# Graph network layer: seeds and first-layer evictions in turn on ScalarE, the edge features' low part later on VectorE, and even row counts in three transfers

### Which function is being tuned?

```python
ei = jnp.concatenate([x[src], edge_attr], axis=-1)
core = jnp.maximum(ei @ W1 + b1, 0.0) @ W2 + b2
gate = jax.nn.sigmoid(ei @ Wg + bg)
agg = jax.ops.segment_sum(gate * core, dst, num_segments=x.shape[0])
out = layernorm(agg + x) * gamma + beta
return layernorm(x + out)
```

### What does the change do?

ScalarE's second b2 seed is put between the two first-layer evictions (seed 0, eviction 0, seed 1, eviction 1, where it was seed 0, seed 1, eviction 0, eviction 1). VectorE makes the low part of the next edge features after the hidden low part of this quad, where it was before it. The table is padded so that its last store writes 128 rows and not 106, and each transfer of the last 106 rows of x, sums and output is split in one of 96 and one of 10 rows.

```diff
-    node_table = nc.dram_tensor("node_table", (N, 2 * H), F32).ap()
+    node_table = nc.dram_tensor("node_table", (NT * P, 2 * H), F32).ap()
...
+        def norm_parts(c):
+
+            first = c * P * NR
+            if c < NCHUNKS:
+                return [(slice(0, P), NR, slice(first, first + P * NR))]
+            whole = NREST // 16 * 16
+            return [(slice(0, whole), 1, slice(first, first + whole)), (slice(whole, NREST), 1, slice(first + whole, N))]
...
-                m = min(P, N - t * P)
+
                 sp.wait_ge(table_biased, t + 1)
-                sp.dma_start(node_table[t * P:t * P + m, :], tab_out[0:m, t % TS, :]).then_inc(table_stored[t % TS], 16)
+                sp.dma_start(node_table[t * P:(t + 1) * P, :], tab_out[:, t % TS, :]).then_inc(table_stored[t % TS], 16)
...
                 sp.wait_ge(n_applied, c + 1)
-                sp.dma_start(out[at, :].rearrange("(p r) f -> p r f", r=R), n_sum[0:rows, q, 0:R, :]).then_inc(n_stored[q], 16)
+                for rows, R, at in norm_parts(c):
+                    sp.dma_start(out[at, :].rearrange("(p r) f -> p r f", r=R), n_sum[rows, q, 0:R, :]).then_inc(n_stored[q], 16)
...
-            def seed_core(q, first=False):
-                for half in range(2):
-                    if not first:
-
-                        act.wait_ge(msg_done, q * 2 + (half - 1))
-                    nc.scalar.activation(ps_c[:, half * 2:half * 2 + 2, :], b2_b[:, half * 2:half * 2 + 2, :],
-                                         ACT.Copy).then_inc(c_seeded, 1)
-
-            def hidden_high(q, p):
-                act.wait_ge(h_first, q + 1)
-                nc.scalar.activation(h_hi[:, p, 0], ps_h[:, 0], ACT.Relu).then_inc(hhi_done, 1)
-                act.wait_ge(h_ready, q + 1)
-                nc.scalar.activation(h_hi[:, p, 1], ps_h[:, 1], ACT.Relu).then_inc(hhi_done, 1)
+            def seed_core(q, half, first=False):
+                if not first:
+
+                    act.wait_ge(msg_done, q * 2 + (half - 1))
+                nc.scalar.activation(ps_c[:, half * 2:half * 2 + 2, :], b2_b[:, half * 2:half * 2 + 2, :],
+                                     ACT.Copy).then_inc(c_seeded, 1)
+
+            def hidden_high(q, p, half):
+                act.wait_ge((h_first, h_ready)[half], q + 1)
+                nc.scalar.activation(h_hi[:, p, half], ps_h[:, half], ACT.Relu).then_inc(hhi_done, 1)
...
-                if n >= 1:
-                    seed_core(q - 1, first=n == 1)
                 if n >= 2:
 
                     act.wait_ge(core_ready, q - 1)
-                hidden_high(q, i % 2)
+                for half in range(2):
+                    if n >= 1:
+                        seed_core(q - 1, half, first=n == 1)
+                    hidden_high(q, i % 2, half)
...
+                hidden_low(q, p)
                 if not last:
                     ea_low(q + 1, 1 - p, h, j)
-                hidden_low(q, p)
```

More of the change, by code:

```diff
@@ L353, in load_x @@
             def load_x(c):
-                rows, R, at = norm_rows(c)
-                sp.dma_start(x_rows(c)[0:rows, 0:R, :], x[at, :].rearrange("(p r) f -> p r f", r=R)).then_inc(n_x_loaded[c], 16)
+                for rows, R, at in norm_parts(c):
+                    sp.dma_start(x_rows(c)[rows, 0:R, :], x[at, :].rearrange("(p r) f -> p r f", r=R)).then_inc(n_x_loaded[c], 16)
             def load_sum(c):
-                q, (rows, R, at) = c % NS, norm_rows(c)
+                q = c % NS
                 if c >= NS:
                     sp.wait_ge(n_stored[q], 16 * (c // NS))
-                sp.dma_start(n_sum[0:rows, q, 0:R, :], node_sum[at, :].rearrange("(p r) f -> p r f", r=R)).then_inc(n_loaded[q], 16)
+                for rows, R, at in norm_parts(c):
+                    sp.dma_start(n_sum[rows, q, 0:R, :], node_sum[at, :].rearrange("(p r) f -> p r f", r=R)).then_inc(n_loaded[q], 16)
             def store(c):
-                q, (rows, R, at) = c % NS, norm_rows(c)
+                q = c % NS
                 sp.wait_ge(n_applied, c + 1)
-                sp.dma_start(out[at, :].rearrange("(p r) f -> p r f", r=R), n_sum[0:rows, q, 0:R, :]).then_inc(n_stored[q], 16)
+                for rows, R, at in norm_parts(c):
+                    sp.dma_start(out[at, :].rearrange("(p r) f -> p r f", r=R), n_sum[rows, q, 0:R, :]).then_inc(n_stored[q], 16)
             sp.wait_ge(h_ready, (more + 1) * QUADS - 2 * RING)
@@ L383, in _ @@
             for q in range(NS):
-                sp.wait_ge(n_stored[q], 16 * ((NC + NS - 1 - q) // NS))
+                sp.wait_ge(n_stored[q], 16 * ((NC + NS - 1 - q) // NS + (q == NCHUNKS % NS)))
         @block.scalar
@@ L480, in _ @@
                 q = ps * QUADS + QUADS
-                seed_core(q - 1)
+                for half in range(2):
+                    seed_core(q - 1, half)
                 msg_high(q - 2)
@@ L894, in moments @@
                 q = c % NS
-                dve.wait_ge(n_loaded[q], 16 * (c // NS + 1))
+                dve.wait_ge(n_loaded[q], 16 * (c // NS + len(norm_parts(c))))
                 for r in range(R):
@@ L964, in add_beta @@
                 v = x_rows(c)[0:rows, 0:R, :]
-                dve.wait_ge(n_x_loaded[c], 16)
+                dve.wait_ge(n_x_loaded[c], 16 * len(norm_parts(c)))
                 nc.vector.tensor_tensor(v, v, beta_b[0:rows, None, :].to_broadcast([rows, R, H]), ALU.add).then_inc(n_xb_done, 1)
```

### Where does the old version spend its time?

How to read it: one execution, slowest core, us unless ns; L and a number is a source line. 1 busy time by engine, 2 the same in 40 slices (tenths; PEclk the granted TensorE clock), 3 DMA queues, 4 the chain that set the end, 5 groups by cost and what they waited for, 6 DMA issues and landing times.

```text
span 1494.6 us, 54833 instructions
## 1 busy us (share of the span) xinstructions
PE 1365.2 (91%) x21772; PEld 1316.0 (88%) x21772; DVE 1153.8 (77%) x2065; ACT 1156.4 (77%) x1721; POOL 1037.2 (69%) x912
## 2 busy tenths in 40 slices
PE   6959999999999999999999999999999999999500
PEld 4749999999999999999999999999999999999400
DVE  3536888877888777787878888878887887877797
ACT  2118888888888888888888888888888888888478
POOL 1437777777777777777777777777777777777100
PEclk9979999999999999999999999999999999999755
DMA  8977777777777777777777777777777777778543
GB/s 286 327 236 213 203 200 197 197 198 197 200 198 197 197 197 197 198 198 197 197 198 198 200 198 198 197 198 199 197 196 198 198 199 199 198 199 283 154 150 135
DMA packets 125196, 303.52 MB, mean 203 GB/s; under 512 B 18924, under 2 KB 57286, under 8 KB 125045
## 3 DMA queue, kind: packets, MB, share of 16 engines
q0 software_dynamic: 76640, 227.34, 57.4%
q1 hardware_dynamic: 48229, 75.48, 16.0%
q10 hardware_dynamic: 288, 0.26, 0.1%
HBM read 274.48 MB, written 34.93 MB: 207 GB/s over the span
## 4 chain that ended last, share of the span: by engine, by line
PE 78%; POOL 8%; DVE 5%; issue 4%; DMA 3%; ACT 1%; POOLq 0%; SPq 0%; ACTq 0%; DVEq 0%
PE ps_cb L652 37%; PE ps_sb L644 12%; PE ps_hb L636 9%; PE ps_gb L639 8%; POOL gat L997 7%; PE ps_hb L626 6%; PE ps_hb L552 4%; DMA node_table<-n_sum 1%; DVE n_sum L934 1%; DVE n_sum L921 1%; POOL node_sum L1010 1%; DVE n_bn L897 1%; PE ps_cb L602 1%; DMA gat<-node_table,src_idx 1%; DMA x_raw<-in_xT 1%
## 5 line engine op out<-in xcount | busy, mean ns | idle before, releaser
L997 POOL DMA_INDIRECT gat<-node_table,src_idx x832 | 898.5, 1080 | 273.5 <-issue 252.6
L652 PE MATMUL ps_cb<-w_hi,h_lo 64*128 64x256 f32 x3264 | 494.8, 292 | 2.2 <-DMA gat<-node_table,src_idx 0.8
L652 PE MATMUL ps_cb<-w_hi,h_hi 64*128 64x256 f32 x3264 | 495.7, 291 | 0.0
L652 PE MATMUL ps_cb<-w_lo,h_hi 64*128 64x256 f32 x3264 | 474.7, 278 | 0.0
L644 PE MATMUL ps_sb<-m_hi,sel 64*128 64x256 f32 x1632 | 424.6, 291 | 0.0
L807 DVE TENSOR_TENSOR msg<-ps_cb,gate 128x512 f32<-128x512 f32 x416 | 268.0, 686 | 200.3 <-PE ps_cb L652 195.8
L644 PE MATMUL ps_sb<-m_lo,sel 64*128 64x256 f32 x1632 | 404.1, 278 | 0.0
L419 ACT ACTIVATE ps_cb<-b_b 128x512 f32<-128x512 f32 x416 | 249.3, 602 | 187.4 <-DVE msg L807 178.4
L652 PEld LDWEIGHTS ps_cb<-w_hi,h_lo 64*128 64x128 f32 x3264 | 319.9, 185 | 32.4 <-issue 20.8
L652 PEld LDWEIGHTS ps_cb<-w_lo,h_hi 64*128 64x128 f32 x3264 | 323.1, 185 | 0.0
L652 PEld LDWEIGHTS ps_cb<-w_hi,h_hi 64*128 64x128 f32 x3264 | 321.9, 185 | 0.0
(11 more groups left out here) (107 smaller groups left out, 2897.0 us busy)
## 6 DMA issues: line engine op xcount, KB each, us to landing
ea_raw<-in_eaT SPq DMA_DIRECT2D x138, 192.0 KB
gat<-node_table,src_idx POOLq DMA_INDIRECT x832
node_table<-n_sum SPq DMA_DIRECT2D x48, 256.0 KB, 7.3
n_sum<-node_sum SPq DMA_DIRECT2D x16, 384.0 KB, 3.7
out<-n_sum SPq DMA_DIRECT2D x16, 384.0 KB, 2.5
x_raw<-in_xT SPq DMA_DIRECT2D x6, 896.0 KB, 11.2
node_sum<-in_x SPq DMA_DIRECT2D x6, 896.0 KB
n_x<-in_x SPq DMA_DIRECT2D x8, 384.0 KB, 9.5
```

Of the source, the lines that this page charges most:

```text
L652: return nc.tensor.matmul(ps_c[:, bank * 2 + t, :], a[rows, p, bank, c, t * P:(t + 1) * P], w[rows, c, :], start=False, stop=(k == 11 and ...
L997: nc.gpsimd.indirect_dma_start(gat[:, i, t, :], None, node_table, bass.IndirectOffsetOnAxis(ap=src_idx[:, col:col + 1], axis=0)).then_inc( ...
```

### How fast was the old version?

| what | before |
|---|---|
| median of 3 runs (lowest to highest) | 1495.25 us (1494.97 to 1501.47) |
| the profiled execution: its own time, and the span of its profile | 1496.42 us, 1494.6 us |
| TensorE busy, share of the span | 1365.2 us, 91% |
| VectorE busy | 1153.8 us, 77% |
| ScalarE busy | 1156.4 us, 77% |
| GpSimd busy (issue gaps between instructions not counted) | 1037.2 us, 69% |
| last store of the node table, on the chain that ended last | 93.61 to 101.01 us |
| mean time of a gather on GpSimd, and issue gap before it | 1.080 us, about 0.30 us |

### What happened to the run time?

Change in run time: -1.8%.

The changed kernel takes 1468.03 us (median of 4 runs, 1464.62 to 1469.82) against 1495.11 us before: a ratio of 0.9816 with a 95% interval of 0.9801 to 0.9831, 27 us or 1.8% faster.

What follows compares the result with a forecast made beforehand. The prediction took GpSimd's gathers to bound the edge stage and counted nothing for the engine orders. Transfers alone, 2.3 us at the output and 2.8 at the table, gave 1495.25 - 5.1 = 1490.1 us, range 1484.5 to 1496.0.

Steps and rivals of the forecast that it cites:

- GpSimd as the limit: Edge stage: GpSimd's gathers, 6.15 us for a quad, set the pace, so the new engine orders count nothing.
- The first move: Second layer of the edge stage: both hidden low parts end about 0.1 us earlier, counted as no gain.
- The second seed's delay: Start of the second layer: the second seed ends about 0.5 us later, near 705.65, counted as no loss.
- The transfers: Table's last store and last output store, both on the path: 5.1 us saved in sum.
- the last store of the table: Before the first gather: the 7.40 us store of 106 rows, made even, saves about 2.8 us, all kept.
- The last stores of the output: End of the kernel: the 106-row store of about 2.9 us, split in 96 and 10 rows, saves 2.3 us.
- The way to slower: Second layer: late second seed stalls TensorE 0.1 us beyond slack in 208 quads, 1511 us; chance of slower 0.11.

### Why was the prediction wrong?

**The main cause of the gain** is that VectorE's low part of the hidden layer ends earlier in every quad (four tiles of 128 edges, 208 of them in the edge stage), which closes a hole in TensorE's work. TensorE's program waits for this low part ahead of the last pair of products of the second layer, and behind that pair it transposes the next quad's rows. (These products belong to the quad before and do not read that low part; the transposes behind them overwrite the PSUM bank from which it is made.) Before, the low part ended 5.95 us after the transposes of a quad had begun, and in 177 of 178 quads TensorE's weight loads stood still ahead of the wait, 0.16 us in the mean. Now it ends at 5.77, a hole of over 0.02 us is left in 8 of 176 quads, and the median quad takes 6.02 us instead of 6.17. Over the whole edge stage (first to last gather) that is 1258.9 us against 1278.1, 19.2 of the 27 us. The rest, about 8 us, lies outside it and goes with the transfers. That the gain does not come through GpSimd is shown by leaving out its adds of window sums, which takes it off the path: so run, the kernel before took 1493.46 us with a mean quad of 6.18 us, and the changed kernel 1456.39 us with one of 6.03 us.

**GpSimd as the limit: the step that failed.** The forecast said that GpSimd's gathers set the edge stage's pace, since it went from one instruction to the next with only issue gaps between, and so counted nothing for the new orders. With the window adds taken from GpSimd in the kernel before (66 instructions, 127 us with their gaps) the kernel took 1493.46 us and not 1495.06, and GpSimd, given this room, waited 85 us for free buffers. Two readings of the old trace would have said so. The rows of every quad between 200 and 1300 us had landed before TensorE's transposes took them, 4.0 us before at the median and over 1.6 us in nine quads of ten. And TensorE took up its loads again 0.05 to 0.19 us after the low part's end (in one quad 707.01, then 707.14 us). An engine with no wait in its record can still be one that only just keeps step; who waits for it decides.

**ScalarE's order.** The forecast let the low part end 0.1 us earlier and the second seed 0.5 us later and called it small moves inside a cycle set elsewhere. The first move was sized right: with this order alone the low part ended 0.12 us earlier and the median quad took 0.10 us less. But it was on the path: 208 x 0.10 = 21 us at most, 14.4 us measured (1480.65 us). TensorE waited 8.8 us for gathered rows in this kernel, where it had waited 0.8, so part of the difference was given back there. The second seed's delay started the second layer 0.08 us later, and no loss from it shows: the wait further on, which the earlier low part removed, had covered it.

**VectorE's order.** Alone it made the kernel 52.7 us slower (1547.73 us), in a way that the forecast did not have. It does not move the low part's end when ScalarE's order is the old one. It moves VectorE's other work against the gathers. In the kernel before, of 712 gathers between 200 and 1300 us, 195 took over 1.1 us; each of the 195 had started while VectorE made the selection matrix (119) or the messages' low part (76), and each ended 0.81 to 0.83 us after that instruction's end. In its place with VectorE's order alone, 233 of 682 were long, 150 of them behind the messages' low part, where gathers now began earlier in it and so were stopped for longer (a mean of 1.56 us for a gather begun in it, where it was 1.29). No gather was stopped by the product of core and gate, nor by the hidden low part in this kernel and the one before: these read PSUM and one tensor of SBUF, the others read two tensors of SBUF. The GPSIMD Engine Reference of the Trainium skill (section 1, Specifications) says that GpSimd's SBUF interfaces are shared with VectorE, with contention against VectorE instructions that have two SBUF inputs; the trace agrees in each of these cases. That the price passes through GpSimd is shown: without the window adds this same kernel took 1492.35 us. Why this order makes the gathers meet the low part nearer its start is read from the beat in the trace, and was not tried.

**VectorE's order on top of the other parts** is worth what is left: 1495.1 - 8.4 (transfers alone) - 14.4 (ScalarE's order alone) = 1472.3 us, and the changed kernel takes 1468.0. These 4 us are a difference of medians of different kernels, not a run, and each of the three is known to about 2.4 us either way: that this part gains anything by itself is not shown clear of noise. The low part ends 0.06 us earlier with it, for it no longer has the edge features' low part ahead of it; its second half now waits for ScalarE's second high part.

**What is given back.** The changed kernel's loop needs 6.02 us for a quad: without the window adds TensorE's weight loads are busy for 1099.7 of 1100 us, so this is TensorE's own work. With the adds TensorE now and then waits for rows (15 waits of its matmuls, 8.6 us, and 6 of its loads, 3.4 us), and the mean quad is 6.08 us. Without them the changed kernel took 1456.39 us: 11.6 us of the gain are lost to this.

**The transfers** were in the sum with 5.1 us and gave 8.4 (interval of the ratio 0.9931 to 0.9964, so 5.4 to 10.3 us). The mis-sized term was the last store of the table: 2.8 us were forecast, without a working, and it went from 7.40 to 2.04 us. The last stores of the output, forecast with 2.3 us, are within the 1.6 to 3.2 us by which the stretch behind the last gather became shorter in the changed kernel and in that of the transfers alone. 106 rows moved at 34 to 52 GB/s where whole chunks reach 391 to 413, a twelfth to an eighth. DMA: Bandwidth & Descriptors of the Trainium skill (Why a DMA increments its semaphore by 16 and not by 1) says that a transfer is spread over the largest number of engines up to 16 that divides the outer dimension, which makes 16 for 128 or 96. By that rule 106 rows go over 2, and the ratio is 2/16; the traces agree: while the 106 rows were stored (1491.0 to 1493.5 us) the 16 engines were busy for a share of 0.13, and 0.98 in whole chunks (1484.0 to 1484.8 us).

**The way to slower** that was named, a stall at the second layer for the late seed, did not come: the second layer started 0.08 us later, and the kernel with ScalarE's order alone was faster all the same.

### What carries over to other kernels?

Before an engine is named as the limit, ask how long its result lay ready when the next engine took it: gaps of issue alone between its instructions prove only that it keeps step, and taking a tenth of its work away tests it in one run. An order of VectorE's work has two prices, its place in the chain and the moments at which it stops GpSimd: look for instructions with two SBUF inputs where gathers start, and run each part of a change alone and together, since one that costs 3.5% alone need not cost anything beside the others. Give a transfer on the path a row count that is a multiple of 16, even by padding the target.

### What did the runs show of the hardware?

A gather (a GpSimd indirect transfer of 128 rows of 2 KB) takes 0.95 us. If VectorE is in an instruction with two SBUF inputs when the gather starts, the gather ends 0.82 us after that instruction does (0.81 to 0.83 us in the kernel before), as if it had stood still until then: up to 1.76 us in all with VectorE's order alone, and up to 2.01 us in that kernel without window adds, where one began at the messages' low part's very start. The reverse was not seen: in the kernel before, 119 instructions for the messages' low part started inside a gather, and all took 1.22 or 1.23 us, as the others did. One such case, GpSimd first, then VectorE, timeline of 709 to 715 us:

```profile
712.67 0.95 POOL L997 DMA_INDIRECT gat<-node_table,src_idx  x1 [0.30 <-issue]
713.93 1.48 POOL L997 DMA_INDIRECT gat<-node_table,src_idx  x1 [0.30 <-issue]
```

```profile
713.36 1.22 DVE L811 TENSOR_TENSOR m_lo<-msg,m_hi 128x1024 fp32r<-128x1024 f32 x1
```

The second gather starts at 713.93 inside it and ends at 715.41, 0.83 us after the low part's end at 714.58. In the kernel before, gathers and loop kept step over the whole stage: the first gather of a quad was issued 11.2 to 12.7 us ahead of its transposes, in a pattern that came back every three quads without drift (12.6 us at quad 14, 12.7 us at quad 158). Such stops may hold the two in step; that was not tested.
